# Final weighing moved four tiles behind the scores, gathers regrouped, and the start of the attention stage rearranged

## The diff under test

In the attention stage, the third parts of batch 0 are made by DVE instead of POOL, three of the six k pieces of the first stack are issued by ACT's queue instead of SyncE's, and TensorE makes products whose results nobody reads: three and five fp32 ones of 512 columns (`warm_up`), and two bf16 ones ahead of each of the row-score tiles but the first. In the leaf stage POOL issues 16 gathers instead of 8: rows of q and k of batches 0 and 1. In the final stage the rows of v of a batch are gathered after q and k of the next, the weighing of a tile follows four tiles behind its scores instead of two, the turned weights have four buffers instead of two, and the split of v is made at the last tile of a batch instead of the second.

```diff
@@ -41,7 +41,7 @@
 PAIRS2 = -(-ALL_SLOTS // 2)
 BLOCKS = -(-PAIRS2 // 2)
 SCATTER_AT = (4, 7, 10, 13, 17, 21, 25, 29)
-GATHER_AT = (38, 40, 42, 44, 59, 62, 65, 68)
+GATHER_AT = (34, 35, 37, 38, 40, 41, 43, 44, 57, 58, 60, 61, 63, 64, 66, 67)
 WARM = 30
 PARTS = 3
 PAIRS = ((0, 0), (0, 1), (1, 0), (1, 1), (0, 2), (2, 0))
@@ -481,11 +481,11 @@
                         load(rows.rearrange("(s p) d -> p s d", p=P),
                              zeros[:, :].unsqueeze(1).broadcast_to([P, last - first, D]), cleared)
 
-                def stack(g, sides="qk"):
+                def stack(g, sides="qk", pairs=PAIRS):
 
                     rows = slice(HG * DH * (g % 2), HG * DH * (g % 2 + 1))
                     heads = slice(HG * g, HG * (g + 1))
-                    for n, (qp, kp) in enumerate(PAIRS):
+                    for n, (qp, kp) in enumerate(pairs):
                         terms = slice(DH * n, DH * (n + 1))
                         f = g // 2
                         if "q" in sides:
@@ -516,7 +516,7 @@
                 sp.wait_ge(parts_done, 1)
                 stack(0, "q")
                 sp.wait_ge(parts_done, 2)
-                stack(0, "k")
+                stack(0, "k", PAIRS[0:3])
                 stack(1)
                 sp.wait_ge(parts_done, 3)
                 stack(2)
@@ -655,8 +655,7 @@
                     pool.tensor_tensor(parts[:, 2, n, :], rest[:, :], parts[:, 1, n, :],
                                        ALU.subtract).then_inc(parts_done, 1)
 
-                for n in range(3):
-                    third_part(0, n)
+                pool.wait_ge(route_set, 5)
                 pool.wait_ge(parts_done, 3)
                 pool.memset(ks[SK:SK + 2, :, :], 1.0).then_inc(ones_set, 1)
                 pool.wait_ge(ones_set, 1)
@@ -784,6 +783,10 @@
                 weight_high(1)
                 for key in FRONT:
                     front(at0, key)
+                act.wait_ge(parts_done, 2)
+                for n in range(3, len(PAIRS)):
+                    act.dma_start(ks[DH * n:DH * (n + 1), 0:HG, :],
+                                  parts[0:HG * DH, PAIRS[n][1], 1, :]).then_inc(stacked[0], 16)
                 for n in range(len(V_TILES)):
                     values(at0, n)
                 weight_high(2)
@@ -866,6 +869,10 @@
                         dve.tensor_tensor(rest[:, :], s, parts[:, 0, n, :], ALU.subtract).then_inc(d_done, 1)
                         done(at, key)
                         dve.tensor_copy(parts[:, 1, n, :], rest[:, :]).then_inc(part2_done, 1)
+                        if at[0] == "before":
+                            dve.wait_ge(part2_done, n + 1)
+                            dve.tensor_tensor(parts[:, 2, n, :], rest[:, :], parts[:, 1, n, :],
+                                              ALU.subtract).then_inc(parts_done, 1)
 
                 def rlink(b, name, ins):
                     ins.then_inc(links, 1)
@@ -1285,10 +1292,18 @@
                                           for k in range(KC)])
                         mm.then_inc(d_full, 1)
 
+                def warm_up(count):
+
+                    for _ in range(count):
+                        pe.matmul(ps_o[:, :], identf[:, :], identf[:, :].unsqueeze(1).broadcast_to([P, T, P]), start=True,
+                                  stop=True)
+
                 at0 = ("before", 0)
                 pe.wait_ge(ident_loaded, 16)
                 front(at0, ("cT",), 0)
                 front(at0, ("xT",), 0)
+                pe.wait_ge(dve_setup, 1)
+                warm_up(3)
                 pe.wait_ge(w_split, 1)
                 front(at0, ("q",), 0)
                 pe.wait_ge(w_split, 2)
@@ -1296,11 +1311,14 @@
                 front(at0, ("k", 1), 0)
                 for n in range(len(V_TILES)):
                     values(at0, n)
-                pe.wait_ge(dve_setup, 1)
                 pe.wait_ge(node_loaded, 16 * 3)
                 pe.wait_ge(pool_setup, 2)
+                warm_up(5)
                 pe.wait_ge(dve_setup, 3)
                 for n in range(LEAD):
+                    if n > 0:
+                        for _ in range(2):
+                            pe.matmul(ps_o[:, :], identb[0:SK, :], qs[0:SK, 0, 0:N], start=True, stop=True)
                     row_scores(at0, (0, n))
                     if n == HG * T + 1:
                         turn_max(at0, 0, 1)
@@ -1431,11 +1449,11 @@
                     if p in SCATTER_AT:
                         scatter_rows(pool, B, SCATTER_AT.index(p) + T)
                     if p in GATHER_AT:
-                        r, t = divmod(GATHER_AT.index(p), T)
-                        if t == 0:
+                        r, n = divmod(GATHER_AT.index(p), 2 * T)
+                        if n == 0:
                             pool.wait_ge(leaf_placed, B)
                             rows_stored(pool, r)
-                        gather_rows(pool, 0, r, t)
+                        gather_rows(pool, n // T, r, n % T)
 
             def scalar(act):
                 def turned(p):
@@ -1560,9 +1578,12 @@
             def sem3(name):
                 return keep.enter_context(nc.semaphore(name))
 
+            LAST, WEIGH_LAG = T * B, 4
+            RESULT_LAG, TURNED = WEIGH_LAG + 1, WEIGH_LAG
+
             v2 = sb3("v2", [P, 2, 2, T, D], F32R)
             p2 = sb3("p2", [P, 2, T, N])
-            p2T = sb3("p2T", [P, 2, 2, N], F32R)
+            p2T = sb3("p2T", [P, 2, TURNED, N], F32R)
             res = res3
             nmax, nmaxs = sb3("nmax", [P, 2, T]), sb3("nmaxs", [P, 2, T])
             sums, rs2 = sb3("sums", [P, 2, T]), sb3("rs2", [P, 2, T])
@@ -1576,7 +1597,6 @@
             sum_done, y_full, y_done = sem3("sum_done"), sem3("y3_full"), sem3("y3_done")
 
 
-            LAST, RESULT_LAG = T * B, 3
 
             H_ORDER = [("turn", n) for n in range(T)]
             for n in range(LAST + 1):
@@ -1617,21 +1637,21 @@
 
 
             def gpsimd(pool):
-                for t in range(T):
-                    gather_rows(pool, 1, 0, t)
+                def gather_values(b):
+                    if b >= 2:
+                        pool.wait_ge(v_done, b - 1)
+                    for t in range(T):
+                        gather_rows(pool, b, BR - 1, t)
+
                 rows_stored(pool, BR - 1)
-                for t in range(T):
-                    gather_rows(pool, 0, BR - 1, t)
-                for b in range(1, B):
-                    for r in range(1 if b == 1 else 0, BR):
-                        if b >= 2 and r == 0:
-                            pool.wait_ge(h_full, h_number(b - 2, ("turn", 1)) + 1)
-                        if b >= 2 and r == 1:
-                            pool.wait_ge(h_full, h_number(b - 2, ("turn", 3)) + 1)
-                        if b >= 2 and r == 2:
-                            pool.wait_ge(v_done, b - 1)
+                gather_values(0)
+                for b in range(2, B):
+                    for r in range(2):
+                        pool.wait_ge(h_full, h_number(b - 2, ("turn", 2 * r + 1)) + 1)
                         for t in range(T):
                             gather_rows(pool, b, r, t)
+                    gather_values(b - 1)
+                gather_values(B - 1)
 
 
             def scalar(act):
@@ -1651,9 +1671,9 @@
                                    accum_out=sums[:, b % 2, t:t + 1]).then_inc(x_done, 1)
 
                 def weights(b, t):
-                    if T * b + t >= 2:
-                        act.wait_ge(y_full, T * b + t - 1)
-                    high(b, ("p", t), p2T[:, 0, t % 2, :])
+                    if T * b + t >= TURNED:
+                        act.wait_ge(y_full, T * b + t - TURNED + 1)
+                    high(b, ("p", t), p2T[:, 0, (T * b + t) % TURNED, :])
 
                 def values_high(b):
                     act.wait_ge(gathered[2][b % 2], 16 * T * (b // 2 + 1))
@@ -1671,7 +1691,7 @@
                         weights(*divmod(n - 1, T))
                     if n < LAST:
                         exps(b, t)
-                        if t == 1:
+                        if t == T - 1:
                             values_high(b)
 
 
@@ -1695,7 +1715,8 @@
                                       ALU.mult).then_inc(x_max, 1)
 
                 def weights(b, t):
-                    low(b, ("p", t), p2T[:, 1, t % 2, :], p2T[:, 0, t % 2, :])
+                    n = (T * b + t) % TURNED
+                    low(b, ("p", t), p2T[:, 1, n, :], p2T[:, 0, n, :])
 
                 def values_low(b):
                     dve.wait_ge(v_high, b + 1)
@@ -1721,7 +1742,7 @@
                         turned(b + 1, t)
                     if 0 < n <= LAST:
                         weights(*divmod(n - 1, T))
-                    if n < LAST and t == 1:
+                    if n < LAST and t == T - 1:
                         values_low(b)
                     if n >= RESULT_LAG:
                         result(*divmod(n - RESULT_LAG, T))
@@ -1761,7 +1782,7 @@
```

(8 more changed lines are left out.)

## The program it belongs to

```python
def _fff(x, node_w, node_b, w1, b1, w2, b2):
    for _ in range(DEPTH):
        score = jnp.einsum('nd,nd->n', xf, node_w[cur]) + node_b[cur]
        cur = 2 * cur + 1 + (score >= 0).astype(jnp.int32)
    leaf = cur - N_NODES
    ...            # two layers of the leaf chosen, hidden 64 wide
attn = jax.nn.softmax(jnp.einsum('bqd,bkd->bqk', q, k) * scale, axis=-1)
return jnp.einsum('bqk,bkd->bqd', attn, v)
...
x = x + _L0_xattn_ref(_layernorm(x), ctx_1024, ...)
x = x + _L0_ffn_ref(_layernorm(x), ...)
```

## Baseline

| | before |
|---|---|
| median of 3 runs | 1292.25 us (1287.59 to 1293.3) |
| profiled execution | 1292.47 us, span 1290.7 us |
| TensorE busy | 1180.0 us (91%) |
| DVE, ACT, POOL busy | 864.2, 702.9, 507.7 us |
| TensorE busy, 1190 to 1270 us (final stage) | 19.4 to 19.7 of each 20 us |
| TensorE busy, 1270 to 1291 us (end) | 15.86 of 21 us |

### Profiler output for the unedited kernel

How to read it: one execution, slowest core, us unless ns; L and a number is a source line. 1 busy time by engine, 2 the same in 40 slices (tenths; PEclk the granted TensorE clock), 3 DMA queues, 4 the chain that set the end, 5 groups by cost and what they waited for, 6 DMA issues and landing times.

```text
span 1290.7 us, 22633 instructions
## 1 busy us (share of the span) xinstructions
PE 1180.0 (91%) x8301; PEld 634.2 (49%) x8301; DVE 864.2 (67%) x1379; ACT 702.9 (54%) x1490; POOL 507.7 (39%) x723
## 2 busy tenths in 40 slices
PE   6698999899899999999998999989988899988998
PEld 5234354335434443543354354435323477767887
DVE  4776767777677867777776778667772333345776
ACT  3055755565566656566655666555655155544554
POOL 2412201424234324414242342334153366677770
PEclk9579999999999999999999999999999899998999
DMA  3860644545153506524251544155112799974552
GB/s 110 105 176 11 103 80 153 102 58 152 50 74 75 164 17 85 116 95 63 50 152 50 75 86 152 51 79 111 45 54 95 293 335 326 318 239 127 176 171 82
DMA packets 125213, 156.75 MB, mean 121 GB/s; under 512 B 13648, under 2 KB 105904, under 8 KB 124720
## 3 DMA queue, kind: packets, MB, share of 16 engines
q1 hardware_dynamic: 115072, 129.08, 40.3%
q0 software_dynamic: 9216, 25.18, 6.9%
q10 hardware_dynamic: 816, 1.05, 0.2%
HBM read 59.31 MB, written 57.93 MB: 91 GB/s over the span
## 4 chain that ended last, share of the span: by engine, by line
PE 65%; DVE 19%; ACT 6%; issue 4%; DMA 3%; POOL 2%; SPq 2%; POOLq 0%; DVEq 0%; ACTq 0%
PE ps_o L1144 11%; PE ps_a L1126 9%; DVE rowmax L832 9%; PE ps_d L324 7%; PE ps_d L1104 7%; PE ps L324 5%; PE ps_d L1106 4%; PE ps L1521 3%; PE ps L1530 3%; PE ps_a L324 3%; PE ps L1511 3%; DVE rest L866 2%; PE ps_d L331 2%; SPq L468 2%; ACT shared L712 2%
## 5 line engine op out<-in xcount | busy, mean ns | idle before, releaser
L832 DVE TENSOR_REDUCE rowmax<-ps_d 128x1 f32<-128x640 f32 (+3 forms) x512 | 506.2, 1019 | 102.5 <-PE ps_d L1107 96.1
L712 ACT ACTIVATE shared<-ps_a 128x512 f32<-128x512 f32 (+1 forms) x1020 | 457.7, 521 | 214.1 <-PE ps_a L1126 208.5
L1126 PE MATMUL ps_a<-qs,ks 98*128 98x512 bf16 (+1 forms) x1020 | 278.1, 345 | 7.4 <-ACT shared L712 7.0
L1104 PE MATMUL ps_d<-ks,qs 96*128 96x512 bf16 x512 | 203.8, 398 | 46.6 <-DVE rowmax L832 24.5
L1144 PE MATMUL ps_o<-shared,v_sb 128*17 128x512 f32 (+3 forms) x2048 | 233.0, 524 | 8.9 <-ACT pv_sb L768 4.7
L1126 PEld LDWEIGHTS ps_a<-qs,ks 98*128 98x128 bf16 x1020 | 78.3, 98 | 211.9 <-ACT shared L712 134.7
L1106 PE MATMUL ps_d<-ks,qs 96*128 96x128 bf16 (+3 forms) x512 | 158.0, 309 | 0.0
L646 POOL TENSOR_TENSOR carrier_p<-half 128x1 f32<-128x1 f32 x128 | 25.1, 196 | 322.2 <-ACT shared L712 322.2
L1107 PE MATMUL ps_d<-maskb,identb 128*128 128x128 bf16 x512 | 115.6, 226 | 0.0
L655 POOL TENSOR_TENSOR work<-rest,work 128x1024 bf16<-128x1024 f32 x24 | 51.1, 2130 | 158.4 <-DVE work L868 158.4
L350 POOL DMA_INDIRECT sorted_in<-y,place x96 | 95.0, 990 | 43.5 <-issue 26.6
(11 more groups left out here) (174 smaller groups left out, 1658.7 us busy)
## 6 DMA issues: line engine op xcount, KB each, us to landing
ks<-work SPq DMA_DIRECT2D x192, 128.0 KB, 4.7
y_in<-sorted_in SPq DMA_DIRECT2D x70, 256.0 KB, 4.6
qs<-work SPq DMA_DIRECT2D x192, 64.0 KB, 4.4
sorted_in<-zeros SPq DMA_DIRECT2D x18, 512.0 KB, 4.2
sorted_in<-zeros SPq DMA_DIRECT2D x12, 640.0 KB, 6.5
sorted_out_q<-o_out SPq DMA_DIRECT2D x23, 256.0 KB, 4.0
sorted_out_k<-o_out SPq DMA_DIRECT2D x23, 256.0 KB, 3.8
sorted_out_v<-o_out SPq DMA_DIRECT2D x23, 256.0 KB, 3.6
```

Of the source, the lines that this page charges most:

```text
L712: act.activation(probs[:, u % 3, h, c:N], a_slot(own, ("e", u, h))[:, c:N], ACT.Exp, scale=SCALE1).then_inc(a_done, 1)
L832: dve.tensor_reduce(rowmax[:, h // HG, t, h % HG:h % HG + 1], s[:, 0:N + P * (t + 1)], AX.X, ALU.max, negate=True).then_inc(d_done, 1)
L1104: pe.matmul(s[:, 0:N], q, ks[0:SK, h, 0:N], start=True, stop=True)
L1126: pe.matmul(s[:, c:N], ks[0:SK + 2, HG * g + h, tiles(jt)], qs[0:SK + 2, HG * g + h, c:N], start=True, stop=True).then_inc(a_full, 1)
```

## On the chip

Run time went down by 0.67%.

The changed kernel takes 1285.57 us (median of 16 runs, 1281.19 to 1288.51), the kernel before 1293.03 us beside it (16 runs). The ratio is 0.9933, 95% interval 0.992 to 0.9945: faster by 0.67%. The profiled execution took 1287.25 us, its span is 1285.5 us.

A forecast was written before the change was run, and what follows sets the result against it. TensorE, busy 91% of the span, was taken as the limit through its idle time and clock. Front minus 6, final stage minus 9 and leaf stage plus 1.5 were summed to about minus 14 us: 1278 us, range 1268 to 1289.

The forecast's parts named there:

- The front: forecast 6 us: Attention stage ahead of and in batch 0: earlier row scores and a higher TensorE clock, minus 6 us.
- an earlier start of the row scores: Ahead of batch 0: faster third parts and ks issues on two queues bring stacks earlier; 2.5 us booked.
- full clock in the row scores: Row scores of batch 0: clock up from 0.50 gives only about 2 us, as DVE sets most of the pace.
- full clock in the first units of batch 0: First units of batch 0: full TensorE clock gives back about 1.5 us.
- The fear that idle products would delay the row scores: Ahead of the row scores: five fp32 idle products, some 4.3 us, stand behind the values, so 2.5 us booked.
- The strongest adverse case of the prediction: Row scores: clock stays at half, idle products make 28 tiles about 0.8 us slower each; about 1304 us.
- The final stage: forecast minus 9: Final stage: less idle at the seam, better clock, smoother following stretch and covered last turning, minus 9 us.
- the 5 us that were booked: Seam to the final stage: of 8.2 us TensorE idle time 3 remain as ramp, minus 5 us.
- the 1 booked for the clock: Seam to the final stage, clock 0.84 before: about 1 us gained from the clock.
- the 3 us for the stretch behind it and for the end: Final stage: 1.5 us in the stretch after the seam and at buffers, 1.5 us at the last tile.
- the 1.5 us booked: End of the final stage: the last weighs cover the turning of the last tile, minus 1.5 us.
- The leaf stage: forecast plus 1.5: Leaf stage: eight more gathers and 1 MB more DMA, mostly absorbed by prefetched weights and rows, cost 1.5 us.

## Review

### Why the prediction was right in its direction, and wrong in where the gain lies

**The outcome and its cause.** The change made the kernel 0.67% faster (ratio 0.9933, interval 0.992 to 0.9945), 7.5 us by the medians; 14 were forecast, and the 1285.57 us lie inside the stated range of 1268 to 1289. The cause of the gain is the front of the attention stage: the front alone, added to the kernel before, gave a ratio of 0.9958 (0.9938 to 0.9977), 5.4 us. The other part, the new places of the gathers and the later weighing, gave 0.9994 (0.9971 to 1.0018) alone: nothing that can be measured. The rest of the ratio, 0.0019, is within these intervals. The traces agree: the five kernels with the whole front reach the leaf stage at 1020.8 to 1022.8 us, the two without it at 1027.6 and 1031.4.

**The front: forecast 6 us, and all three terms mis-sized.** The terms were an earlier start of the row scores, 2.5 us, full clock in the row scores, 2, and full clock in the first units of batch 0, 1.5. Measured, they were 1.6, 4.6 and 2.7. The first products of batch 0 (before, then changed) and ACT's first copy of its weighed values out of PSUM (`pv_sb`) show it:

```profile
L1312 PE MATMUL ps_a<-qs,ks x4: 609/631/632, 70.2 to 71.6; 98*128 98x512 bf16 x4
L1330 PE MATMUL ps_a<-qs,ks x4: 377/378/389, 63.9 to 65.0; 98*128 98x512 bf16 x4
...
98.60 0.59 ACT L768 ACTIVATE pv_sb<-ps_o 128x512 f32<-128x512 f32 x1
89.64 0.59 ACT L767 ACTIVATE pv_sb<-ps_o 128x512 f32<-128x512 f32 x1
```

The start moved from 39.76 to 38.13 us: three issues on each of two queues took 3.27 and 2.59 us, not half of the 4.39 that six on one took. The stretch from there to the first products shrank from 30.4 to 25.8 us. The term for the clock in it was too small by more than half. The reason given was that DVE, not TensorE, sets the pace because it was busy for 17.49 of 20 us. That leaves 2.5 us idle in 20, nearly 4 in 30, and all of it went: with the clock at 1.00 DVE was busy for 19.93 of 20 us. With two PSUM slots in turn, the slower products of a tile delayed the row maxima: DVE waited for them 8.8 us in 13 waits, and in the changed kernel 3.7 us in one.

So the changed kernel was 9.0 us ahead in the first units of batch 0. It lost part of that again, which the prediction had not foreseen: in batch 1 TensorE waits for the next stacks, longer than before, and the granted clock behind the wait is lower. The waits (245 to 275 us before, 236 to 269 us changed), and the 8 us behind each (the clock is the last figure but two, 0.61 instead of 0.79):

```profile
PE ps_d L1104 <- DMA ks<-work: 2.6, 1, 2.6
PE ps_d L1111 <- DMA ks<-work: 3.7, 1, 3.7
...
255.79:263.79 8.00, 7.96 (x40) 2.94 (x41) 2.87 (x3) 3.05 (x6) 0.78 (x2) 0.79 1.06 120
248.13:256.13 8.00, 8.00 (x37) 3.38 (x37) 2.61 (x3) 3.26 (x6) 0.32 (x2) 0.61 0.81 96
```

Behind it the lead was 6.6 us, and 5.2 where the leaf stage starts. That the front's sum came out near the forecast is therefore luck: two terms too small, one too large, and a loss that stood in no sum.

That it was the clock was shown by taking the idle products out of the changed kernel: the granted clock was 0.50 again in 40 to 60 us, the first products of batch 0 came at 68.3 instead of 63.9 us, the lead behind batch 1's wait was 1.6 instead of 6.6 us, and the time went to 1291.78 us, a ratio of 0.9971 to the kernel before (0.9953 to 0.9989), 4.9 us less gain. The fear that idle products would delay the row scores was not borne out: without them the scores started at 37.9 us, with them at 38.13. The strongest adverse case of the prediction, half clock in spite of the idle products, did not come: the clock was 1.00.

**The final stage: forecast minus 9, measured minus 4.7.** The mechanism at the seam, where the leaf stage hands over to the final stage, was right: the wait of 5.5 us for rows of k is gone, and TensorE is busy for 16.12 instead of 11.75 us in 1150 to 1170. From the end of the leaf stage to 1180 us its idle time fell from 9.0 to 3.9 us, the 5 us that were booked, and its busy time in the whole stage by 0.9 us, the 1 booked for the clock. What was too hopeful were the 3 us for the stretch behind it and for the end: TensorE's idle time after 1180 us rose from 3.4 to 4.8 us. In the middle the stage runs as before (in 1210 to 1240 us TensorE is busy for 29.36 us of 30, before for 29.37). At the last tile the 1.5 us booked did not come: the split of v of the last batch now stands at its last tile, on the path to its weighing. The timeline of the changed kernel, PE and DVE:

```profile
1273.89 1.23 DVE L377 TENSOR_TENSOR v<-rows,v 128x1024 fp32r<-128x1024 f32 x1 [0.92 <-ACT v L1682]
1275.04 0.48 DVE L1732 SCALAR_TENSOR_TENSOR res<-ps,rs,res 128x256 f32<-128x256 f32 x1
...
1275.57 6.02 PE L324 MATMUL ps<-v,p2T 128*128 128x256 f32 x48 [1.94 <-DVE res L1732]
```

The last four weighings run in one piece of 6.02 us, as hoped, but TensorE stood still for 1.94 us ahead of them, behind the split of 1.23 us and a result. The later weighing by itself is worth nothing that can be measured: with the front and the later weighing, but the eight gathers of batch 1 still at the seam, the kernel took 1288.15 us, with the front alone 1287.78, both beside 1295.29 before.

**The leaf stage: forecast plus 1.5, measured plus 4.7 in the two profiled executions.** This is the term that failed. The prediction took the prefetched weights and rows to absorb most of eight more gathers. From the first page turned to the last product the stage took 127.6 us with 16 gathers (125.6 and 126.8 in two other kernels that have them at the same places) and 120.0 to 122.9 us with eight, in three kernels. Against the kernel with the front alone (leaf stage 120.0, final stage 138.7 us) the stage is 7.6 us longer and the final stage 7.1 shorter: the sizes depend on the trace compared, the balance does not. TensorE's products of the first layer waited 5.4 us where it was 0.6 (and 14.1 instead of 9.5 us on its weight loads), and for the rows loaded from memory no longer than before. The profile names no releaser for these waits ("issue"), but all eight of them end 0.1 us after POOL has copied the weights of a pair, and the kernel makes the first layer wait for that copy. From the first to the last gather of k POOL makes eight gathers of 0.97 and ten copies of weights of 0.96 us, 17.4 us together:

```profile
1122.43 0.97 POOL L362 DMA_INDIRECT rows<-sorted_out_k,leaf_place  x1
...
1143.14 0.97 POOL L362 DMA_INDIRECT rows<-sorted_out_k,leaf_place  x1 [0.16 <-issue]
```

With the gaps between them it takes 21.7 us, and 21.8 us at the gathers of q; ten pairs at TensorE's own pace take 16.9 us (120.0 us for 71 pairs, the stage with eight gathers). So POOL's lead over TensorE runs out.

That the one pays for the other was shown by moving the eight gathers of batch 1 back to the seam, with all else as changed: the leaf stage fell by 7.6 us to 120.0, the final stage rose by 7.4 to 139.0, and the ratio was 0.995 (0.9934 to 0.9966), close to the 0.9933 of the whole. From the first page of the leaf stage to the last result the kernel before takes 259.2 us, the changed one 259.2. That it is POOL's pace was borne out by putting a copy of the same length in place of every second gather (the gathers of batch 1 stood at the seam again): POOL's two stretches took 19.3 and 19.2 us, 5.0 less together, and the leaf stage 122.8 us, 4.8 less. With the same 16 gathers further apart the leaf stage took 124.4 us and the sum was 256.1 us, but the ratio, 0.9916 (0.9883 to 0.9949), does not set it apart from the changed kernel: whether it matters how dense they stand is not settled.

**What stays open.** Why gathers among the copies leave longer gaps on POOL than copies of the same length do. A gather that holds up the reading of the next pair's registers, or its traffic, would fit; neither was isolated.

### What to carry to other kernels

Work moved from a wait into a busy stage is paid there with the engine that issues it: add up that engine's operations in the stretch where it lands (issue, copies and the gaps between them) against the pace of the stage; whether spreading them helps was not settled here. Ask of a gain made early which later wait it will meet. An engine busy for 87% at a stage's pace is not its limit: when two buffers couple it to a slower clock, its 13% of idle time can be the gain to book, as it was here. When a split is moved later to free a queue, look at the last round, where nothing covers it.

### What the runs showed of the hardware

TensorE stayed at the granted clock of 0.50, its lower level of 1.2 GHz, from 40 to 60 us and mostly to 80 us while the profile has it busy for 16.86 and 18.43 of 20 us; ahead of the row scores it had stood idle for 7.84 us. In the changed kernel, behind a wait of 3.7 us for the stacks of batch 1, it was 0.61 over the next 8 us though the profile has TensorE busy throughout. With idle products between the tiles (busy 19.11 of 20 us) it was at 1.00, 2.4 GHz, from the first tile on. The Trainium skill says in "TensorE: Matmul & The Clock Gate", Part 1, that "the default state is throttled, and activity releases the throttle"; this case's traces agree so far as more activity brought the clock up, with 0.50 in the two kernels shown without idle products and 1.00 with them.

A gather of 128 rows holds POOL for 0.97 us, and gathers behind one another start 1.25 us apart. The Trainium skill says in "DMA: Bandwidth & Descriptors", section "SWDGE vs HWDGE vs iDMA", that for DMAs issued from GpSimd a core of that engine computes the descriptors in software; the 0.97 us that each gather takes there fits that, though no run shows what POOL does in them.
